# Depthwise residual convolutions: layer-0 matmuls issued in front of the far-neighbour matmuls of a channel step

## The edit

`layer0(n)` is called before `far_neighbours(q - 1)` in TensorE's step instead of behind it. Nothing else is changed.

```diff
                     if i == 9 and exists(v - 1):
                         begin_sums(1, v - 1)
+                    if exists(v):
+                        layer0(n)
                     if 0 <= q - 1 < CHANNELS:
                         far_neighbours(q - 1)
-                    if exists(v):
-                        layer0(n)
                     if i == 3 and exists(v + 1):
                         end_sums(0, v + 1)
```

## The computation

```python
# x: (32, 384, 56, 56)
def _gn(v, G=32, eps=1e-5):
    g = v.reshape(B_, G, C_ // G, H_, W_)
    m = jnp.mean(g, axis=(2, 3, 4), keepdims=True)
    s = jnp.var(g, axis=(2, 3, 4), keepdims=True)
    return ((g - m) / jnp.sqrt(s + eps)).reshape(v.shape)

def _L0_conv_ref(x, pe, weight, bias):     # weight (384, 1, 56, 1)
    xp = x + pe
    x_cat = jnp.concatenate([xp, xp[:, :, :H - 1, :]], axis=2)
    out = lax.conv_general_dilated(x_cat, weight, (1, 1), 'VALID', feature_group_count=C)
    return out + bias[None, :, None, None]

def _L1_conv_ref(x, k):                    # k (384, 1, 3, 3), padding 1
    return lax.conv_general_dilated(x, k, (1, 1), ((1, 1), (1, 1)), feature_group_count=C)

x = x + _L0_conv_ref(_gn(x), pe, weight, bias)
x = x + _L1_conv_ref(_gn(x), k)
```

## The kernel as it stood

| | |
|---|---|
| median time, 3 runs | 1325.9 us |
| profiled execution: time, span | 1324.68 us, 1322.9 us |
| TensorE matmul busy | 1270.2 us, 96% |
| ScalarE / VectorE / GpSimd busy | 89% / 85% / 84% |
| mean granted TensorE clock | 0.999 |
| chain that ended last, PE | 93% |

### One profiled run, no edit

How to read it: one execution, slowest core, us unless ns; L and a number is a source line. 1 busy time by engine, 2 the same in 40 slices (tenths; PEclk the granted TensorE clock), 3 DMA queues, 4 the chain that set the end, 5 groups by cost and what they waited for, 6 DMA issues and landing times.

```text
span 1322.9 us, 42045 instructions
## 1 busy us (share of the span) xinstructions
PE 1270.2 (96%) x14848; PEld 703.1 (53%) x14848; DVE 1128.6 (85%) x1892; ACT 1172.4 (89%) x4770; POOL 1105.0 (84%) x1929
## 2 busy tenths in 40 slices
PE   0689999999999999999999999999999999999998
PEld 0235555555555555555555555555555555555555
DVE  3579989988998988899898899889889989988853
ACT  5699999999999999999999999999999999999740
POOL 1499889889888988988888898898889889888842
PEclk9999999999999999999999999999999999999999
DMA  9529999999999999999999999999999999998533
GB/s 377 211 99 323 310 323 325 328 330 324 322 314 331 318 329 331 330 305 329 326 327 327 328 327 315 321 323 330 325 327 326 310 329 325 327 328 307 186 144 154
DMA packets 123362, 402.49 MB, mean 304 GB/s; under 512 B 15120, under 2 KB 16656, under 8 KB 123152
## 3 DMA queue, kind: packets, MB, share of 16 engines
q1 hardware_dynamic: 123056, 399.79, 86.4%
q10 hardware_dynamic: 96, 0.01, 0.0%
HBM read 220.65 MB, written 176.16 MB: 300 GB/s over the span
## 4 chain that ended last, share of the span: by engine, by line
PE 93%; POOL 3%; ACT 1%; DVE 1%; issue 1%; DMA 1%; ACTq 0%; SPq 0%; DVEq 0%; POOLq 0%
PE conv L355 24%; PE conv L376 23%; PE conv L347 22%; PE conv L363 19%; POOL XN L597 3%; PE sums L433 1%; DMA X<-x 1%; PE sums L400 0%; ACTq L544 0%; PE sums L411 0%; PE sums L393 0%; ACT SKIP L493 0%; ACT SKIP L490 0%; PE sums L391 0%; PE sums L408 0%
## 5 line engine op out<-in xcount | busy, mean ns | idle before, releaser
L597 POOL TENSOR_SCALAR XN<-X,NEG,SCALE 128x336 f32<-128x336 f32 x1792 | 1080.8, 621 | 26.3 <-PE conv L363 26.1
L376 PE MATMUL conv<-XN,W 64*57 64x448 f32 x3072 | 721.0, 542 | 21.7 <-POOL XN L597 18.1
L355 PE MATMUL conv<-XN,W 64*56 64x448 f32 x3072 | 734.1, 541 | 0.1
L347 PE MATMUL conv<-XN,W 64*56 64x448 f32 x3072 | 720.0, 540 | 1.9 <-POOL XN L597 1.7
L363 PE MATMUL conv<-XN,W 64*56 64x432 f32 x3072 | 706.9, 527 | 0.0
L301 DVE TENSOR_TENSOR X<-conv,X 128x896 f32<-128x896 f32 x384 | 415.3, 1081 | 88.0 <-PE conv L363 87.7
L493 ACT ACTIVATE SKIP<-X 128x336 bf16<-128x336 f32 x1024 | 477.8, 469 | 2.9 <-issue 2.9
L292 DVE TENSOR_TENSOR X<-conv,X 128x896 f32<-128x896 f32 (+1 forms) x512 | 424.1, 829 | 15.2 <-PE conv L376 15.0
L376 PEld LDWEIGHTS conv<-XN,W 64*57 64x57 f32 x3072 | 201.2, 128 | 176.2 <-issue 136.4
L363 PEld LDWEIGHTS conv<-XN,W 64*56 64x56 f32 x3072 | 214.3, 126 | 98.6 <-issue 58.0
L355 PEld LDWEIGHTS conv<-XN,W 64*56 64x56 f32 x3072 | 207.5, 126 | 95.6 <-PE conv L347 27.1
(11 more groups left out here) (40 smaller groups left out, 577.8 us busy)
## 6 DMA issues: line engine op xcount, KB each, us to landing
X<-x SPq DMA_DIRECT2D x384, 448.0 KB, 5.4
out<-X SPq DMA_DIRECT2D x384, 448.0 KB, 4.2
W<-w SPq DMA_DIRECT2D x32, 1008.0 KB, 8.5
W<-w SPq DMA_DIRECT2D x32, 348.0 KB, 6.1
GAIN<-X SPq DMA_DIRECT2D x64, 42.0 KB
W<-ROWS SPq DMA_DIRECT2D x120, 1.3 KB
W<-ROWS ACTq DMA_DIRECT2D x8, 1.3 KB
MARKS<-marks SPq DMA_DIRECT2D x1, 57.5 KB, 6.6
```

The costliest lines, as they stand in the source:

```text
L347: nc.tensor.matmul(conv1[q // 2 % 2][LIVE[s], q % 2, 0:N], W1[u // 2 % 2][PART[s], c, 1, :], normalised(1, u)[PART[s], c].rearrange("p b v ...
L355: nc.tensor.matmul(conv1[q // 2 % 2][LIVE[s], q % 2, 0:N], W1[u // 2 % 2][PART[1 - s], c, 2 - 2 * s, :], normalised(1, u)[PART[1 - s], c]. ...
L376: nc.tensor.matmul(conv0[WIDE[s], n % 3, 0:N], W0[u // 2 % 2][PART[s], c, 0:OUT], normalised(0, u)[PART[s], c].rearrange("p b v -> p (b v) ...
L597: last = nc.gpsimd.tensor_scalar(normalised(l, u)[:, :, b, :], X[u % NX][:, :, b, :], NEG[l][u % 2][:, b:b + 1], SCALE[l][u % 2][:, b:b + ...
```

## On the chip

The kernel now needs 2.1% more time.

The changed kernel takes 1354.36 us (1354.18 to 1354.65, 4 runs) against 1326.01 us beside it; the ratio is 1.0214, 95% interval 1.0196 to 1.0231. The amount of work is the same; the time went into waits that go around between TensorE and VectorE.

The account below looks back on a forecast made before the run. The prediction took TensorE's conv matmuls, in two parallel streams, to bound the kernel. Far pairs ending later, twice per unit over 64 units at 0.05 us, made 6 us slower, nothing off the stream's length: 1332 us, range 1322 to 1350.

Parts of the forecast that it names:

- That TensorE bounds the kernel, and that starting layer 0 first saves nothing: TensorE's conv matmuls: diagonal and crossed streams already run side by side, last pairs beginning at 658.75 and 658.79; nothing saved.
- That the loss goes through VectorE's conv1 add to the even centre matmuls: Loop through VectorE: far pair ends, conv1 add follows for 1.09 us, next even centre begins 0.33 us behind its partner.
- The example for the centre's wait: Rows cited for the VectorE loop: add at 659.46 for 1.09 us, next even centre only at 660.96.
- That a far pair ends 0.04 to 0.07 us later, at two adds per unit that a centre waits for, 6 us in all: Crossed stream against layer 0: lateness taken from a 0.04 us start gap; 2 x 64 x 0.05 = 6 us slower.
- That a far matmul cannot begin before the layer-0 matmul in front of it: TensorE's issue order: the crossed stream, 0.33 us ahead before, could no longer run ahead of the diagonal one.
- The way to a faster kernel: Constant rows or sums in crossed stream: layer 0 stops queueing, 0.1 us back per unit, 1319.5 us; faster chance 0.17.

## Review

### Why the prediction was wrong in size

The main cause: a far-neighbour matmul that is issued behind layer 0 is reported as complete only after layer 0, whenever it ran itself. By the trace's records of the semaphores its signal came 0.085 us or more ahead of layer 0's in each of 737 steps before the change, and 0.085 us or more behind it in each of them after the change. VectorE's conv1 add waits for that report, the centre matmul two steps on waits for the add, and so the loop between the two engines got longer. Making VectorE's add wait for layer 0 in the old kernel, with nothing changed on TensorE, cost 18.8 us by itself (1343.1 against 1324.4 us), where the change cost 28.4 (1354.4 against 1326.0 us).

- **That TensorE bounds the kernel, and that starting layer 0 first saves nothing: right.** The two streams of matmuls run side by side in both traces, and a pass of layer 0 takes 0.54 us in both.
- **That the loss goes through VectorE's conv1 add to the even centre matmuls: right, but not the whole path, and read from a row that shows another wait.** That add waited 124.0 us instead of 88.0. The reorder at even steps alone, whose far matmuls the add waits for, cost 24.6 us; at odd steps alone it cost 7.3 us. Layer 0 is on the path too: its weight loads waited 58.5 us for VectorE's other add (L292) instead of 8.0, the centre's 32.5 us for the conv1 add instead of 19.7. How much of the 58.5 us comes from VectorE's lateness, and how much from layer 0's earlier place in the queue, was not taken apart. The example for the centre's wait, a centre matmul at 660.96 us behind an add at 659.46, is the first centre of a unit. Its add had ended at 659.46 + 1.09 = 660.55, and what it waited for was the normalised buffer from GpSimd:

```profile
660.96 0.13 PEld L347 LDWEIGHTS conv<-XN,W 64*56 64x56 f32 x2 [0.20 <-POOL XN L597]
```

- **That a far pair ends 0.04 to 0.07 us later, at two adds per unit that a centre waits for, 6 us in all: wrong, and this is the term that failed.** It was taken from the 0.04 us between two starts, as if a far matmul's completion followed its own start. What counts is the completion of the layer-0 matmul in front. The adds that found VectorE idle began 0.143 us after the end of the far matmuls before, and 0.228 us after the end of layer 0 after the change. So the signal is some 0.08 us late even where both end together, and where the crossed stream is ahead its whole lead is lost: at one step of an odd unit the far matmuls ended at 663.32 us, layer 0 at 664.00, the far signals came at 664.095 and 664.137, and the add began at 664.23. Nor was it two adds per unit: 201 of 300 adds waited, about four per unit, against 102 before; and of the two that waited before, the rows of 200 us have a centre behind only about one (10 waits of a centre against 21 of the add). A unit got 0.49 us longer where the sum had 0.10. (The mean unit before was 19.39 us, not 19.65, which changes nothing in the sum.)
- **That a far matmul cannot begin before the layer-0 matmul in front of it: wrong.** In that same step it began at 662.32, and layer 0 at 663.08. Only its completion signal keeps the order of the queue. The Trainium skill, page "TensorE: Matmul & The Clock Gate", section "The mechanism" of part 3, says that matmuls keep program order in start and in end. For completion, this case's signals agree (the far signals 0.085 us behind those of layer 0, 0.8 us after the far matmuls' own modelled end); for the start the trace shows otherwise here, by 0.76 us, and the measurement decides.
- **The way to a faster kernel, 0.1 us per unit back where sums or constant rows stand in front of the far matmuls: did not come.** The steps with sums got longer with the reorder: with only the odd steps reordered, step i = 3 took 1.77 us instead of 1.71 in even units.
- **The range, 1322 to 1350 us, ended 4.4 us too low,** for the same mis-sized term.

A waiting matmul was the tempting explanation, since layer 0 waits for VectorE and for the normalised buffer, and such a wait could hold the far matmuls behind it. With those waits alone moved in front of the far matmuls, the weight loads of these did wait for the buffer (3.5 us in the 200 us looked at), but the kernel lost only 2.3 us (1328.5 against 1326.2), so it is a side cost. Reordering only the step i = 0 cost nothing (1326.4 us): the conv1 adds waited 19.0 us more, and VectorE's pause for the statistics three steps later got 19.6 us shorter.

A longer wait of GpSimd for the normalised buffers is not what costs most. GpSimd waited 49.4 us instead of 26.3 after the change, but only 19.0 us in the run with the added wait on VectorE, which lost 18.8 us, and 22.4 us with layer 0 in front at all steps but i = 0 and 6, which lost 17.8 us. With layer 0's waits alone moved it waited 42.3 us, and the loss was 2.3 us.

What stays open: the 7.3 us of the odd steps, part of which shows at the steps with sums (i = 3 and i = 9), was not taken apart, nor were the some 10 us between the 18.8 and the 28.4. Part of them may still belong to GpSimd's buffers. The added wait is not the same lateness step for step either, and it was measured on another occasion, beside 1324.4 us for the kernel before and not 1326.0. The shares do not add up exactly (24.6 + 7.3 = 31.9 against 28.4 us). The trace shows when a matmul starts and models its end, so that the far matmul had truly written its result before layer 0 did is read from it, not proven. That the signals came in queue order is what the semaphore records show, and the run with the added wait shows that lateness of this kind costs most of the time. Why TensorE keeps this order no run shows.

### What to carry to other kernels

In a stream of matmuls that run on different parts of the array, place a matmul for which another engine waits in front of independent ones: here it started up to 0.76 us ahead of them when it was issued behind them, and was still reported later. When two engines wait for each other in a loop, size a change by the time at which the signal reaches the consumer (its start minus the producer's end, in rows), not by the starts of the producers. The idle time of the consumer is no measure of the loss by itself: 19 us more of it cost nothing where a pause followed. Before blaming a wait, move it alone and time it.

### What the runs showed of the hardware that was not expected

Matmuls on different quarters of the array started out of queue order by up to 0.76 us (662.32 against 663.08), while their semaphores were raised in queue order in each of 737 steps, before the change and after it. With far matmuls in front VectorE began 0.143 us after their end; with layer 0 in front it began 0.20 to 0.23 us after layer 0's end. The far matmuls and layer 0 raise four semaphores in a step, and where these follow each other directly they are 0.042 to 0.043 us apart, though the second passes of layer 0's two halves start only 0.006 us apart in the same step (664.010 and 664.052 us against 663.460 and 663.466). The same page of the Trainium skill, section "The cost: per-tile semaphore tail", says that the increments of several tiles' matmuls follow one another and gives about 26 ns for each. Two more increments (those of layer 0's two halves) would by that be an estimated 0.05 us. That they follow one another agrees with this case; for their size the semaphore records have 0.085 us for the two, and the measurement decides. A reorder of half the steps cost 7.3 or 24.6 us depending only on which half.
